# A fourth buffer for the decays of a selective scan, in SBUF, and decays made three units ahead

**Profile.** One profiled execution on the slowest core, in us unless ns is written; L12 is line 12 of the kernel. 1 busy time (PEld: TensorE's weight loads), 2 busy tenths in 40 slices (PEclk: granted clock), 3 DMA queues, 4 the chain that ended last, 5 costly groups with the idle time before them and its releaser, 6 DMA issues. The chain is left out here.

```text
span 2133.5 us, 23092 instructions
## 1 busy us (share of the span) xinstructions
PE 1658.1 (78%) x5588; PEld 645.0 (30%) x5588; DVE 1845.6 (87%) x2055; ACT 1388.6 (65%) x2629; POOL 1807.7 (85%) x700
## 2 busy tenths in 40 slices
PE   7877979797888889787888897878788885552790
PEld 3322323232322323232323232323232231211790
DVE  6478999999999999999999999999999999998221
ACT  2565677778686868677877777777868685542121
POOL 4385999999999989898989999999999998960556
PEclk9888979898998989898989898989899895656895
DMA  6773366675666675747474756666566656328742
GB/s 231 162 196 85 94 145 158 140 163 132 157 145 148 143 165 115 183 111 174 111 174 115 160 135 148 150 140 163 129 157 143 142 140 158 89 71 295 235 86 64
DMA packets 202065, 312.12 MB, mean 146 GB/s; under 512 B 31680, under 2 KB 99010, under 8 KB 201952
## 3 DMA queue, kind: packets, MB, share of 16 engines
q1 hardware_dynamic: 181424, 247.65, 45.0%
q0 software_dynamic: 19888, 62.32, 14.9%
q10 hardware_dynamic: 640, 1.05, 0.2%
HBM read 85.24 MB, written 39.60 MB: 59 GB/s over the span
## 5 line engine op out<-in xcount | busy, mean ns | idle before, releaser
L1116 DVE TENSOR_TENSOR_SCAN room<-pa,carry,room 128x512 f32<-128x512 f32 x1024 | 1239.4, 1262 | 92.9 <-ACT pa L959 76.8
L1330 POOL TENSOR_TENSOR room<-room 128x2048 f32<-128x2048 f32 x256 | 1181.4, 4627 | 130.3 <-ACT carry L952 130.2
L959 ACT ACTIVATE pa<-room,neg_a 128x512 f32<-128x512 f32 x1024 | 696.5, 688 | 322.2 <-DVE room L1116 318.8
L589 PE MATMUL py<-room,blk 128*32 128x512 f32 x2048 | 343.6, 744 | 160.3 <-DVE gate L1122 94.0
L1102 DVE TENSOR_TENSOR room<-room,pb 128x2048 f32<-128x2048 f32 x176 | 397.7, 2260 | 0.0
L1323 POOL TENSOR_TENSOR room<-room,b_rep 128x2048 f32<-128x2048 f32 x80 | 365.7, 4571 | 7.0 <-DVE room L1116 5.0
L653 PE MATMUL pp<-xs,w_dtx 128*128 128x512 f32 x512 | 248.2, 619 | 14.9 <-DVE du L1042 7.1
L617 PE MATMUL pp<-xsp,w_conv 128*128 128x512 f32 x512 | 242.5, 607 | 6.2 <-ACT xsp L812 6.2
L609 PE MATMUL pp<-xnt,w_in 128*128 128x512 f32 x256 | 168.6, 795 | 79.8 <-ACT xs L819 62.0
L662 PE MATMUL pb<-bc,sel_b 32*128 32x512 f32 x256 | 180.0, 789 | 63.2 <-DVE room L1102 63.2
L589 PEld LDWEIGHTS py<-room,blk 128*32 128x32 f32 x2048 | 45.0, 118 | 358.8 <-issue 210.5
(11 more groups left out here) (190 smaller groups left out, 1796.4 us busy)
## 6 DMA issues: line engine op xcount, KB each, us to landing
room<-du SPq DMA_DIRECT2D x1016, 128.0 KB, 2.4
du<-du POOLq DMA_DIRECT2D x56, 512.0 KB, 5.9
room<-in_L_ffn_w_dram SPq DMA_DIRECT2D x39, 512.0 KB, 7.0
room<-bc_scratch SPq DMA_DIRECT2D x64, 256.0 KB, 4.9
du<-late POOLq DMA_DIRECT2D x28, 512.0 KB, 5.6
combine_scratch<-zeros SPq DMA_DIRECT2D x16, 520.0 KB, 10.4
xt<-in_L_attn_x_dram SPq DMA_DIRECT2D x16, 512.0 KB, 3.6
b_rep<-bc_scratch SPq DMA_DIRECT2D x64, 128.0 KB, 4.7
```

Of the source, the lines that this page charges most:

```text
L589: mm = pe.matmul(py[32 * j:32 * j + 32, :], blk[:], h[:, quad % 4, j, :], start=(g == 0), stop=(g == 3), tile_position=(0, 32 * j))
L959: act.activation(pa[:, decay_bank(t), :], rep[:, c % 2, t % 4, 0, :], ACT.Exp, scale=neg_a[:, a_column(t):a_column(t) + 1]).then_inc(s_exp, 1)
L1116: v.tensor_tensor_scan(h[:, quad % 4, t % 4, :], pa[:, decay_bank(t), :], bq[:, quad % 2, t % 4, :], carry[:, par, t:t + 1], ALU.mult, ALU ...
L1330: pool.tensor_tensor(h[:, quad % 4], h[:, quad % 4], c_rep[:, par, quad % 4, :].unsqueeze(1).broadcast_to((P, 4, T)), ALU.mult).then_inc(s ...
```

**Timings so far.**

- median of 3 runs: 2137.26 us (2135.37 to 2141.5)
- the profiled execution, its time: 2135.28 us
- the profiled execution, its span: 2133.5 us
- PE busy: 1658.1 us (78%)
- VectorE (DVE) busy: 1845.6 us (87%)
- ScalarE (ACT) busy: 1388.6 us (65%)
- GpSimd (POOL) busy: 1807.7 us (85%)

**Task.**

```python
dt = softplus(dt @ W_dt)
A = -exp(A_log)
A_disc = exp(A[None, None] * dt[..., None])              # the decays
Bx = dt[..., None] * Bm[:, :, None, :] * xs[..., None]    # the inputs

def step(h, inp):
    Ad_t, Bx_t, C_t = inp
    h = Ad_t * h + Bx_t
    y = einsum('bdn,bn->bd', h, C_t)
    return (h, y)
```

**Modification.** The decays of unit t lie in `pa` at t mod 4 for 0, 1 and 2, and in a new SBUF tensor `fourth_decay` for 3. They are made three units ahead of their scan. The wait before a decay is for the scan four units back. The tensor `zeros` takes the place of the four small tables of the selection, which become slices of it, and the selection waits until the zeros have been stored.

```diff
-AHEAD = 2
+AHEAD = 3
...
-def decay_bank(t):
-
-    return 1 if t == UNITS - 1 else t % 3
-
-
-def bank_before(t):
-
-    if t == UNITS - 1:
-        return t - 2
-    return t - 3 if t >= 3 else (-4, -1, -2)[t]
...
-        sel.best = sb("best", [P, CAP])
-        sel.place = sb("place", [P, CAP], U32)
-        sel.placef = sb("placef", [P, CAP])
-        sel.token = sb("token", [P, CAP], U32)
+        sel.zeros = sb("zeros", [P, CW])
+        sel.best = sel.zeros[:, 0:CAP]
+        sel.place = sel.zeros[:, CAP:2 * CAP].bitcast(U32)
+        sel.placef = sel.zeros[:, 2 * CAP:3 * CAP]
+        sel.token = sel.zeros[:, 3 * CAP:4 * CAP].bitcast(U32)
...
-        zeros = sb("zeros", [P, CW])
+        zeros = sel.zeros
+        fourth = sb("fourth_decay", [P, T])
...
+        def decay(t):
+
+            return fourth[:] if t % 4 == 3 else pa[:, t % 4, :]
...
-                    atleast(act, s_scan, UNITS * i + bank_before(t) + 1)
-                    act.activation(pa[:, decay_bank(t), :], rep[:, c % 2, t % 4, 0, :], ACT.Exp,
+                    atleast(act, s_scan, UNITS * i + t - 3)
+                    act.activation(decay(t), rep[:, c % 2, t % 4, 0, :], ACT.Exp,
                                    scale=neg_a[:, a_column(t):a_column(t) + 1]).then_inc(s_exp, 1)
...
-                    v.tensor_tensor_scan(h[:, quad % 4, t % 4, :], pa[:, decay_bank(t), :], bq[:, quad % 2, t % 4, :],
+                    v.tensor_tensor_scan(h[:, quad % 4, t % 4, :], decay(t), bq[:, quad % 2, t % 4, :],
                                          carry[:, par, t:t + 1], ALU.mult, ALU.add).then_inc(s_scan, 1)
...
                         if n == 0:
                             v.wait_ge(d_early, 16 * SEGS)
+                            v.wait_ge(d_zero, 16 * (acc_dram.shape[0] // T))
```

More of the change, by code:

```diff
@@ L1147, in early @@
                         v.wait_ge(s_seg, 1)
-                        v.tensor_copy(sel.placef[:], sel.place[:]).then_inc(s_tok_step, 1)
+                        v.tensor_copy(sel.placef, sel.place).then_inc(s_tok_step, 1)
                         v.wait_ge(s_tok_step, 1)
-                        v.tensor_scalar(sel.token[:], sel.placef[:], sel.first_row[:], None, ALU.add).then_inc(s_tok, 1)
+                        v.tensor_scalar(sel.token, sel.placef, sel.first_row[:], None, ALU.add).then_inc(s_tok, 1)
                 def bulk_statistics(g):
```

**Forecast.** The prediction took the scan stage to bound the kernel, with VectorE and GpSimd both close to their limits. It summed 2137 + 215 (GpSimd's longer tiles) + 50 (VectorE's waits, GpSimd running dry) to about 2400 us, range 2270 to 2520.

**Effect.** Run time went up by 10.6%.

The kernel became slower: 2364.47 us against 2137.36 us, a ratio of 1.1063 (95% interval 1.1044 to 1.1082), or 227 us more. The profiled execution after has a span of 2361.5 us.

A forecast was written before the change was run, and what follows sets the result against it.

The forecast's parts named there:

- one mechanism: Scan stage: scans reading decay and input both from SBUF and GpSimd's two-SBUF multiplications exclude each other; forecast about 2400 us.
- both engines stood near their limit in the scan stage: Scan stage before the change: in a steady 200 us VectorE is busy 189.62 and GpSimd 187.49.
- every fourth scan would exclude GpSimd's multiplications: Scan stage: 256 scans now take decay and input from SBUF, and they and GpSimd's two-SBUF multiplications exclude each other.
- GpSimd would carry the loss: Scan stage: GpSimd's tile grows 20 us to 127 us, 13 more than now; over 16 tiles +215 us.
- VectorE's waits for the end of a multiplication would add 50 us: Scan stage: VectorE waits for 4.6 us multiplications, GpSimd runs dry at bad phases; some 3 us a tile, +50 us.
- the hidden waits for decays: Scan stage: scans wait 76.8 us for decays, of which the change removes 50; beside the exclusion this no longer matters.
- without the exclusion the depth would give 50 us and a kernel of 2090 us: Rival, scan stage: no exclusion, only 50 us of decay waits go, kernel ends at 2090 us; chance of faster 0.13.

**Why the prediction was right, and where its sum was not.**

The forecast was 2400 us, by way of one mechanism: a scan that reads both its decays and its inputs from SBUF and GpSimd's multiplications of SBUF operands exclude each other. The kernel took 2364.47 us, 227 us more than before, and that mechanism is the main cause: VectorE's scans from the new SBUF buffer stood waiting for GpSimd's multiplications to end, which cost 328 us, while 89 us of idle time before the scans went. It is shown in four ways. First, all of VectorE's added time lies in the 256 scans that take their decays from SBUF: 2536 ns each in the mean against 1256 ns for the 768 others. Second, 172 of the 173 of them that began beside a multiplication of GpSimd ended 1.08 us after it, and the 83 others took 1.25 us. Third, with GpSimd's multiplication of the states replaced by fills, which write SBUF and do not read it, the 128 scans beside the fills took 1.247 to 1.273 us, and only those that met multiplications stayed long. (That kernel still took 2325.69 us in its one run, with GpSimd kept busier by the fills, so it prices nothing.) Fourth, with the same lead of three units but all four buffers in PSUM (and half of TensorE's copies of B left out to free the bank), the scans took 1262 ns in the mean, as before the change.

Step by step:

- That both engines stood near their limit in the scan stage: right. VectorE was busy 189.62 and GpSimd 187.49 of 200 us before.
- That every fourth scan would exclude GpSimd's multiplications, where no row of the trace before had shown such a pair at work: right where the two met, as above; 83 of the 256 began beside none. The Trainium skill says the same in SBUF — State Buffer, section "Who interferes with whom": a VectorE instruction with two SBUF inputs contends with a GpSimd instruction that reads SBUF, "not with one that only writes it". Traces and runs agree on both halves: 172 scans held until a multiplication ended, 128 beside fills that were not held.
- That GpSimd would carry the loss, its tile growing by 16 scans of 1.26 us, 20 us, of which 13 would show (215 us): this is the step that failed. After the change VectorE was the full engine, busy 199.81 of 200 us, and GpSimd fell to 177.71. GpSimd's busy time within the scan stage grew by 107.5 us in all (1682.07 to 1789.53), or 6.7 us a tile, where 20 was forecast, and its idle time there grew by 124 us (136.8 to 261.0). Most scans came second: 173 began beside a multiplication and waited themselves, while only 62 of GpSimd's 256 multiplications of states and 31 of its 64 shorter ones for u began during such a scan, and were longer by some 0.9 us, not by 1.26.
- That VectorE's waits for the end of a multiplication would add 50 us: the mis-sized term. VectorE lost 328 us to them, less 89 us of idle time before the scans that went. The forecast added 265 us and 227 us came: the total came out near because one term was too large and the other too small, and that closeness is luck.
- That the hidden waits for decays would not matter beside this: right. With the buffer in SBUF and the decays made two units ahead, as before, the kernel took 2353.24 us, 11 us less than with three, and its scans waited only 8 us for decays.
- That without the exclusion the depth would give 50 us and a kernel of 2090 us: too much. With half of TensorE's copies of B over the partitions left out, which frees a PSUM bank, four PSUM buffers and three units of lead took 2156.63 us against 2176.13 us for three buffers and two units: 19.5 us. The waits for decays fell by 68.3 us there, and the waits for GpSimd's inputs rose by 43.2 us. What this depth would give with all the copies in place, and without the exclusion, was not tried.

The zeros that share their bytes with the selection's tables played no part in the loss: the time behind the last scan went from 225.7 to 222.7 us.

**What to carry to other kernels.**

Before a VectorE operand moves from PSUM to SBUF, look at what GpSimd does beside it: the second SBUF input made scans of 1.25 us last up to 5.6 us, although nothing in their own shape had changed. Price such a pair by who comes second and by its phase: the second one pays what is left of the other instruction when it starts (here 1.28 us in the mean over 256 scans, and up to 4.3), whatever its own length. In this profile the loss was no idle time and no wait; it showed as a mean that grew for some instructions of a line (2536 ns, not 1256), so keep groups of different operands apart.

**What the runs showed of the hardware.**

- The exclusion works both ways and by instruction. A scan that came second ended 1.08 us after the multiplication, 0.17 us less than a whole scan of 1.25 us. A multiplication that came second took some 0.9 us longer (5.46 us, not 4.53). The shorter multiplications for u (the product of `du` and `xs`) went from 1262 to 1708 ns in the mean, as 31 of the 64 came second.
- Issuing DMAs on GpSimd did not hold the scans (28 scans beside an issue after the change, 1.247 to 1.254 us).
- In one case the order of the recorded starts did not decide: when GpSimd filled the states with zeros instead of multiplying them, 14 scans that began 0.3 to 0.5 us before a multiplication for the inputs, while GpSimd issued a DMA, ended only 1.09 us after that multiplication. Why is open.
- ScalarE's Exp for the decays took 723 ns into the SBUF buffer and 688 ns into PSUM, from the same source.
